# The last three partial sums of a routed-expert layer: added by TensorE into PSUM instead of by GpSimd and VectorE

## The chip, the core and the metric

One NeuronCore of a Trainium2 chip runs the whole program. The metric is device time in microseconds; the median of three runs of the kernel before is 761.06 us (760.05 to 761.91). One further execution was taken with the hardware profiler; its rows are the only source of durations here.

## What is computed

Two layers in a row on 4 x 256 tokens of width 256, each with its input added and a layer norm behind it. The first is a state-space block. The second holds an attention and a feed-forward part with 16 routed experts (4 of them for each token) and shared experts. Only the end of the second is touched:

```python
def _layernorm(x, axis=-1, eps=1e-05):
    m = jnp.mean(x, axis=axis, keepdims=True)
    v = jnp.var(x, axis=axis, keepdims=True)
    return (x - m) / jnp.sqrt(v + eps)
...
    routed = jnp.einsum('te,teh->th', wfull, down)
...
    return hid + (routed + shared).reshape(b, s, h)
...
x = _layernorm(x + _L0_ffn_ref(x, ...), axis=-1)
```

## The kernel before

The 1024 tokens lie as 8 tiles of 128 tokens (TT = 8) on 128 partitions, each token with 256 float32 values. Five engines run five instruction streams written out by hand; the only order between them is that of semaphores, and each engine takes its own instructions strictly in the order in which they stand.

In the last stage the tokens, sorted by expert, go through in 47 blocks of 128. For each block TensorE makes the expert's matmuls, ScalarE writes the weighted result to a tile y, and GpSimd starts an indirect transfer (L1874) that adds the rows to one of three sums in DRAM. Block b goes to sum b % 3, so that three such transfers can be under way. Sum 0 already holds the residual, the attention output and the shared experts; sums 1 and 2 begin at zero.

After the last block the three sums come back. SyncE's queue waits for the transfers into sum 2 and loads it into accb[:, 1], then sum 0 into hid, then sum 1 into accb[:, 0] (L1823); each sum comes in four pieces of two tiles, called pairs here (pair 0 is tiles 0 and 1). Every pair has a semaphore: ld_e[0] to ld_e[3] count the pairs of sums 2 and 0 together, ld_e[4] to ld_e[7] those of sum 1. These are older semaphores used again, and a listing of the order names them m_ld_chan, m_ld_x0, m_ld_x0b, m_ld_x1 (0 to 3) and m_ld_w0, m_ld_w1, m_ld_w2, m_ld_wx (4 to 7); acc_summed appears as m_ld_wdt.

GpSimd then adds sum 2 to hid pair by pair (L1884, 128x512 each), and VectorE adds sum 1 tile by tile (L2394, 128x256) inside the layer norm (the function `layernorm`, L1036). The layer norm runs in three parts: tiles 0 to 3, 4 and 5, 6 and 7 (LN_PARTS). For each part VectorE adds, takes the statistics (L1042) and aggregates them (L1045, L1047); ScalarE takes the square root (L2178); VectorE makes the reciprocal and one Newton step (L1065 to L1076) and the shift (L1052); for the first two parts ScalarE scales the tiles (L2183), for the last one VectorE does (L1056). SyncE's queue stores a tile once it is scaled (L1835).

PSUM has 8 banks of 512 float32 values for each partition (`ps`). Blocks use all of banks 0 to 7 in turn; the last block's down projection lies in bank 6.

Of the kernel before, what the change touches and what calls it, by code (L numbers as in the profile page):

```python
# [10 lines left out]
ALU = mybir.AluOpType  # L11
ACT = mybir.ActivationFunctionType
# [5 lines left out]
TT = T // P  # L18
# [16 lines left out]
NE, EI, TOPK, NSH = 16, 176, 4, 2  # L35
# [1000 lines left out]
def layernorm(nc, dve, src, dst, keep, ready, st, ag, sq, rc, nw, shift, ln, parts):  # L1036

    bn, stats = keep["bn"], keep["stats"]
    for part, (first, stop) in enumerate(parts):
        for i in range(first, stop):  # L1040
            ready(i)
            nc.vector.bn_stats(bn[:, i, :], src[:, i, :]).then_inc(st, 1)  # L1042
            if i > first:
                dve.wait_ge(st, i)
                nc.vector.bn_aggr(stats[:, i - 1, 0:2], bn[:, i - 1, :]).then_inc(ag, 1)  # L1045
        dve.wait_ge(st, stop)
        nc.vector.bn_aggr(stats[:, stop - 1, 0:2], bn[:, stop - 1, :]).then_inc(ag, 1)  # L1047
        dve.wait_ge(ag, stop)
        of = stats[:, first:stop, :]
        inverse_root(nc, dve, of, 1, LN_EPS, sq, rc, nw, part)  # L1050
        if part < len(parts) - 1:
            nc.vector.scalar_tensor_tensor(out=of[:, :, 4], in0=of[:, :, 0], scalar=-1.0, in1=of[:, :, 3],  # L1052
                                           op0=ALU.mult, op1=ALU.mult).then_inc(shift, 1)
        else:
            for i in range(first, stop):
                nc.vector.tensor_scalar(dst[:, i, :], src[:, i, :], stats[:, i, 0:1], stats[:, i, 3:4],  # L1056
                                        ALU.subtract, ALU.mult).then_inc(ln, 1)


def inverse_root(nc, dve, stats, col, eps, sq, rc, nw, before=0):  # L1060


    r0, n0 = 2 * before, 4 * before
    v, r, t, w = stats[:, :, col], stats[:, :, 3], stats[:, :, 4], stats[:, :, 5]
    nc.vector.tensor_scalar(w, v, eps, None, ALU.add).then_inc(nw, 1)  # L1065
    dve.wait_ge(sq, before + 1)
    nc.vector.reciprocal(r, stats[:, :, 2]).then_inc(rc, 1)
    dve.wait_ge(rc, r0 + 1)
    dve.wait_ge(nw, n0 + 1)
    nc.vector.tensor_tensor(t, r, r, ALU.mult).then_inc(nw, 1)  # L1070
    dve.wait_ge(nw, n0 + 2)
    nc.vector.tensor_tensor(t, t, w, ALU.mult).then_inc(rc, 1)
    dve.wait_ge(rc, r0 + 2)
    nc.vector.tensor_scalar(t, t, -0.5, 1.5, ALU.mult, ALU.add).then_inc(nw, 1)
    dve.wait_ge(nw, n0 + 3)
    nc.vector.tensor_tensor(r, r, t, ALU.mult).then_inc(nw, 1)  # L1076
    dve.wait_ge(nw, n0 + 4)
# [615 lines left out]
def expert_block(nc, ctx, d, keep, ps, space, xn, after, out):  # L1693
# [4 lines left out]
    def sem(name):  # L1698
        return ctx.enter_context(nc.semaphore(f"e_{name}"))

    x1, hid, ident, raw, gate_raw = (keep[k] for k in ("x1", "hid", "ident", "raw", "gate"))
# [8 lines left out]
    stats = keep["stats"]  # L1710

    sq_done, log_done, root, mean_sq = sem("squares"), sem("log"), sem("root"), sem("mean_sq")
# [11 lines left out]
    ld_e, LD0 = keep["ld_scan"][:TT], 16  # L1724
    acc_summed, stored = keep["ld_scan"][TT:]
# [8 lines left out]
    st, ag, sq, rc, nw = (sem(n) for n in ("stat", "aggr", "sqrt", "rec", "newton"))  # L1734
    shift, scaled_out, ln = sem("shift"), sem("scaled_out"), sem("ln")
# [4 lines left out]
    gu_ready, silu_done, am_done, G0 = g_ready, sg_done, aw_done, N_SH  # L1740
    at_ready, ath_done, atl_done = u_ready, ah_done, al_done
    y_ready, y_done, Y0 = dn_ready, dn_free, TT
    sum_done, SUM0 = mean_sq, 2
    LN_PARTS = ((0, 4), (4, 6), (6, 8))
    EARLY = 8
    LATE = ((8, 9), (10, 11, 12), (13, 14), (15,))
# [24 lines left out]
        return {0: (1,), 1: (2,), 2: (3, 4)}.get(b, (b + 2,) if b + 2 < BLOCKS else ())  # L1771

    RANKS = ps[:, 5, 0:TT * NE].rearrange("p (t e) -> p t e", e=NE)
    TOTALS = ps[:, 5, TT * NE:(TT + 1) * NE]

    def last_added(k):
# [61 lines left out]
    def gpsimd(pool):  # L1838
        pool.wait_ge(gh_done, 1)
        nc.gpsimd.tensor_tensor(gate[1][:], gate_raw[:], gate[0][:].bitcast(F32), ALU.subtract).then_inc(gl_done, 1)  # L1840

        def rest(k, cols, high, low):
            pool.wait_ge(high, k + 1)
            nc.gpsimd.tensor_tensor(w[1][:, k, cols], raw[:, k, cols], w[0][:, k, cols].bitcast(F32),
                                    ALU.subtract).then_inc(low, 1)

        def low_expert(e):
            pool.wait_ge(eh_done, e + 1)
            rest_of_expert(nc.gpsimd, e, el_pool)

        for k in range(SH_TILES):
            rest(k, slice(0, 2 * D), wh_done, w_done)
        pool.wait_ge(scaled, TT)
        nc.gpsimd.iota(space.token_of, [[P, TT], [0, 1]], base=0, channel_multiplier=1).then_inc(tokens_made, 1)
        for i in range(TT):
            nc.gpsimd.tensor_tensor(hid[:, i, :], hid[:, i, :], x1[:, i, :], ALU.add).then_inc(x_added, 1)
        for k in range(SH_TILES):
            rest(k, slice(2 * D, 3 * D), dh_done, d_done)
        low_expert(0)
        pool.wait_ge(tokens_made, 1)  # L1860
        pool.wait_ge(keep["filled"], 16 * (1 + ACCS))
        pool.wait_ge(routed, 1)
        for j in reversed(range(TOPK)):
            for i in range(TT):
                nc.gpsimd.indirect_dma_start(out=xs, out_offset=bass.IndirectOffsetOnAxis(  # L1865
                    ap=space.idx[:, i, j:j + 1], axis=0), in_=xrow[:, i, :], in_offset=None).then_inc(sent[j], 16)

        def add_block(b):
            k = b % ACCS
            pool.wait_ge(y_done, Y0 + b + 1)  # L1870
            if b >= ACCS:
                pool.wait_ge(added[k], 16 * (b // ACCS))
            token = xg[:, b % X_BUFS, AT_TOKEN:AT_TOKEN + 1].bitcast(mybir.dt.int32)
            nc.gpsimd.indirect_dma_start(out=acc[k],  # L1874
                                         out_offset=bass.IndirectOffsetOnAxis(ap=token, axis=0),
                                         in_=y[:, b % Y_BUFS, :], in_offset=None, compute_op=ALU.add
                                         ).then_inc(added[k], 16)

        pool.wait_ge(stored, LD0 + 16)
        for b in range(BLOCKS):  # L1880
            add_block(b)
        for i in range(0, TT, 2):
            pool.wait_ge(ld_e[i // 2], LD0 + 16 * (NE // TT + 2))
            nc.gpsimd.tensor_tensor(hid[:, i:i + 2, :], hid[:, i:i + 2, :], space.accb[:, 1, i:i + 2, :], ALU.add  # L1884
                                    ).then_inc(acc_summed, 1)

    def tensor(pe):
        def turn(half):
# [150 lines left out]
        down_block(BLOCKS - 2)  # L2039
        down_block(BLOCKS - 1)  # L2040

    def scalar(act):
        act.wait_ge(keep["made"], 3)
        act.wait_ge(keep["ld_small"], 32)
# [131 lines left out]
        for part, tiles in enumerate(LN_PARTS):  # L2176
            act.wait_ge(ag, tiles[1])
            nc.scalar.activation(stats[:, tiles[0]:tiles[1], 2], stats[:, tiles[0]:tiles[1], 1], ACT.Sqrt,  # L2178
                                 bias=keep["eps"][:, 0:1]).then_inc(sq, 1)
            if part < len(LN_PARTS) - 1:  # L2180
                act.wait_ge(shift, part + 1)
                for i in range(*tiles):
                    nc.scalar.activation(hid[:, i, :], hid[:, i, :], ACT.Identity, bias=stats[:, i, 4:5],  # L2183
                                         scale=stats[:, i, 3:4]).then_inc(scaled_out, 1)

    def vector(dve):
# [71 lines left out]
        def token_slots():  # L2258
            over, nblk, ends, starts, slots, mx = (space.over, space.nblk, space.ends, space.starts, space.slots,
                                                   space.mx)  # L2260
            dve.wait_ge(rank_ready, 1)
            chain(nc.vector.tensor_tensor(over[:], TOTALS.rearrange("p (e a) -> p e a", a=1).to_broadcast([P, NE, TT]),
                                          space.over_at.rearrange("p (a k) -> p a k", a=1).to_broadcast([P, NE, TT]),
# [6 lines left out]
                out=slots[:], in0=starts[:].rearrange("p (a e) -> p a e", a=1).to_broadcast([P, TT, NE]),  # L2270
                scalar=float(P), in1=RANKS, op0=ALU.mult, op1=ALU.add))
            chain(nc.vector.scalar_tensor_tensor(out=mslot, in0=slots[:], scalar=1.0, in1=chosen_f, op0=ALU.add,
# [116 lines left out]

        def last_adds(i):  # L2390
            if i % 2 == 0:
                dve.wait_ge(ld_e[TT // 2 + i // 2], LD0 + 16 * (NE // TT + 1))
                dve.wait_ge(acc_summed, LD0 + i // 2 + 1)
            nc.vector.tensor_tensor(hid[:, i, :], hid[:, i, :], space.accb[:, 0, i, :], ALU.add  # L2394
                                    ).then_inc(sum_done, 1)
            dve.wait_ge(sum_done, SUM0 + i + 1)

        layernorm(nc, dve, hid, hid, keep, last_adds, st, ag, sq, rc, nw, shift, ln, LN_PARTS)

    return sync, gpsimd, tensor, scalar, vector  # L2400

# [151 lines left out]
```

## Time and profile before

| | |
|---|---|
| median of three runs | 761.06 us (760.05 to 761.91) |
| the profiled execution, whole time | 763.43 us |
| the profiled execution, span from first to last instruction | 761.7 us |
| mean granted TensorE clock over the span | 0.941 of full speed |
| busy: TensorE, VectorE, ScalarE, GpSimd | 663.9, 554.6, 468.9, 408.6 us |
| TensorE's last matmul of the program ends at | 731.9 us |
| loads of the three sums issued | 734.3, 736.2 and 740.7 us (sums 2, 0, 1) |
| layer norm on VectorE, first add to last scaling | 745.5 to 759.2 us |

The span holds all instructions; the whole time is 1.7 us longer than the span. A duration is that of an instruction's own record. Matmul records overlap their successors, so that what a row of matmuls costs is the distance from start to start, plus one duration at the end. The granted clock is the share of TensorE's full 2.4 GHz that it was given in a stretch; 0.50 is 1.2 GHz.

### The profile page before, as it was taken

What the parts mean: (1) busy time and instruction counts of PE and PEld (TensorE: products, weight loads), DVE (VectorE), ACT (ScalarE), POOL (GpSimd) and SP (SyncE); (2) the same over time, 40 slices, a digit from 0 to 9 for tenths busy, and PEclk for the clock granted to TensorE, in tenths of its full rate; (3) what the DMA queues carried; (4) which work ended last, traced back from release to release, by engine and by line L of the source; (5) the groups of instructions that cost most, each with busy time, mean ns of one, the idle gap of its engine ahead of it and who ended that gap; (6) DMA issues with size and microseconds to landing.
All of it is one profiled execution on the core that took longest, in us unless ns stands there. A gap on an engine that the chain in (4) does not pass through costs nothing.

```text
span 761.7 us, 12421 instructions
## 1 busy us (share of the span) xinstructions
PE 663.9 (87%) x3733; PEld 518.4 (68%) x3733; DVE 554.6 (73%) x1330; ACT 468.9 (62%) x1088; POOL 408.6 (54%) x350
## 2 busy tenths in 40 slices
PE   6996899999989999999999999998996147999940
PEld 3444455545645888898889898997876137999930
DVE  2689989998899677757784888487667456555516
ACT  4699868777767367736772777366565044666632
POOL 1006999999779854323341443223265744777642
PEclk9998999999999999999999999999999558999975
DMA  8042344334231201000000002950062954777773
GB/s 323 24 77 74 107 125 97 119 89 117 78 97 56 84 24 33 29 28 29 29 29 28 28 29 92 320 189 22 2 262 80 375 174 65 132 129 132 129 150 119
DMA packets 47655, 78.52 MB, mean 103 GB/s; under 512 B 4816, under 2 KB 31056, under 8 KB 47472
## 3 DMA queue, kind: packets, MB, share of 16 engines
q1 hardware_dynamic: 39152, 66.68, 28.3%
q0 software_dynamic: 8304, 10.90, 8.7%
q8 instruction: 28, 0.46, 0.2%
q10 hardware_dynamic: 144, 0.26, 0.1%
q14 instruction: 27, 0.22, 0.1%
HBM read 55.25 MB, written 22.57 MB: 102 GB/s over the span
## 4 chain that ended last, share of the span: by engine, by line
PE 42%; issue 19%; DVE 14%; POOL 13%; ACT 5%; DMA 5%; SPq 0%; POOLq 0%; DVEq 0%; ACTq 0%
PE ps L599 8%; PE ps L2004 5%; PE ps L1084 4%; POOL a_p L1220 4%; PE ps L1086 4%; PE ps L1085 4%; POOL m_ring L456 3%; DMA raw<-xs 3%; PE ps L2024 3%; PE ps L548 3%; DVE m_ring L953 3%; POOL a_wl L1214 3%; PE ps L504 2%; PE ps L557 2%; POOL acc L1874 2%
## 5 line engine op out<-in xcount | busy, mean ns | idle before, releaser
L1220 POOL TENSOR_TENSOR a_p<-a_p,a_rs 128x128 f32<-128x128 f32 x124 | 59.0, 507 | 164.6 <-DVE a_rs L1567 164.6
L599 PE MATMUL ps<-m_ring,ident 128*128 128x512 f32 x256 | 120.7, 599 | 5.5 <-POOL m_ring L456 5.4
L448 POOL TENSOR_TENSOR m_ring<-m_du,m_b_sb 128x1024 f32<-128x1024 f32 x31 | 73.2, 2361 | 60.0 <-DVE m_ring L940 60.0
L456 POOL TENSOR_TENSOR m_ring<-m_ring,m_c_sb 128x1024 f32<-128x1024 f32 x40 | 94.3, 2363 | 15.2 <-DVE m_ring L953 13.7
L1874 POOL DMA_INDIRECT acc<-e_y,raw x47 | 73.2, 1557 | 43.0 <-ACT e_y L2157 40.9
L599 PEld LDWEIGHTS ps<-m_ring,ident 128*128 128x128 f32 x256 | 46.7, 190 | 49.8 <-issue 37.1
L1456 ACT ACTIVATE a_p<-a_p,a_nmax 128x128 f32<-128x128 f32 (+1 forms) x128 | 57.0, 447 | 37.4 <-DVE a_nmax L1560 37.2
L953 DVE TENSOR_TENSOR_SCAN m_ring<-m_first,ps 128x1024 f32<-128x1024 f32 x32 | 72.8, 2275 | 6.6 <-ACT ps L802 4.5
L2004 PE MATMUL ps<-e_moe,e_xt 128*128 x282 | 60.6, 353 | 15.9 <-DVE e_moe L1763 11.6
L953 DVE TENSOR_TENSOR_SCAN m_ring<-ps,m_ring 128x1024 f32<-128x1024 f32 x32 | 72.7, 2272 | 0.1
L802 ACT ACTIVATE ps<-m_delta,m_negA 128x510 f32<-128x510 f32 x64 | 41.5, 680 | 35.5 <-DVE m_ring L953 35.5
L2004 PEld LDWEIGHTS ps<-e_moe,e_xt 128*128 128x128 f32 x282 | 47.4, 200 | 17.7 <-issue 17.7
L1084 PE MATMUL ps<-a_rowsh,a_wh 128*128 128x512 f32 x128 | 52.2, 408 | 0.0
L1086 PE MATMUL ps<-a_rowsh,a_wl 128*128 128x512 f32 x128 | 50.6, 396 | 0.0
L1085 PE MATMUL ps<-a_rowsl,a_wh 128*128 128x512 f32 x128 | 50.5, 394 | 0.0
L2024 PE MATMUL ps<-e_moe,e_at 88*128 x282 | 46.3, 301 | 0.1
L1865 POOL DMA_INDIRECT xs<-e_xrow,rest x32 | 33.4, 1045 | 19.0 <-DVE rest L2277 9.5
L802 ACT ACTIVATE m_first<-m_delta,m_negA 128x510 f32<-128x510 f32 x64 | 42.2, 706 | 0.0
L504 PE MATMUL ps<-m_first 128*128 128x512 f32 x80 | 36.7, 620 | 5.7 <-DMA m_first<-in_xT 5.7
L1448 ACT ACTIVATE a_qh<-ps 128x512 fp32r<-128x512 f32 x32 | 19.0, 593 | 36.6 <-PE ps L1086 36.0
L1464 ACT ACTIVATE a_pT<-ps 128x384 fp32r<-128x384 f32 x64 | 30.1, 499 | 18.2 <-PE ps L1299 18.2
L1214 POOL TENSOR_TENSOR a_wl<-raw,a_wh 128x1024 fp32r<-128x1024 f32 (+1 forms) x16 | 31.8, 1989 | 11.6 <-ACT a_wh L1444 11.6
(277 smaller groups left out, 2026.4 us busy)
## 6 DMA issues: line engine op xcount, KB each, us to landing
raw<-in_attn_w SPq DMA_DIRECT2D x20, 512.0 KB, 3.4
m_c_sb<-bc SPq DMA_DIRECT2D x40, 256.0 KB, 3.5
e_raw<-in_moe_w SPq DMA_DIRECT2D x16, 608.0 KB, 7.7
m_b_sb<-bc SPq DMA_DIRECT2D x32, 256.0 KB, 4.1
xs<-raw SPq DMA_DIRECT2D x1, 6791.5 KB, 26.1
raw<-xs SPq DMA_DIRECT2D x47, 144.5 KB, 2.6
acc<-raw SPq DMA_DIRECT2D x2, 1152.0 KB, 20.8
e_accb<-acc SPq DMA_DIRECT2D x8, 256.0 KB, 5.2
```

The lines of the kernel that those rows point to most:

```text
L448: nc.gpsimd.tensor_tensor(split(slot(n)), du[:, pair_of(ph):pair_of(ph) + 2, halves(ph)], b_sb[:, k % B_BUFS:k % B_BUFS + 1, :].to_broadca ...
L456: nc.gpsimd.tensor_tensor(split(slot(n)), split(slot(n)), c_sb[:, k % C_BUFS:k % C_BUFS + 1, :].to_broadcast([P, 2, HALF]), ALU.mult).then ...
L599: nc.tensor.matmul(ps[:, Y_BANK + c, :], ident[:, :], slot(n)[:, c * HALF:(c + 1) * HALF], start=False, stop=False, skip_group_check=True) ...
L802: e = nc.scalar.activation(decay_of(n)[:, c * HALF:(c + 1) * HALF].rearrange("p (b t) -> p b t", b=2)[:, :, 1:], delta[:, pair_of(ph) + c, ...
L953: nc.vector.tensor_tensor_scan(slot(n), decay_of(n), unit_in, 0.0, ALU.mult, ALU.add).then_inc(scan_done, 1)
L1084: nc.tensor.matmul(out, lh, rh, start=start, stop=False, skip_group_check=True)
L1085: nc.tensor.matmul(out, lh, rl, start=False, stop=False, skip_group_check=True)
L1086: return nc.tensor.matmul(out, ll, rh, start=False, stop=stop, skip_group_check=True)
L1220: nc.gpsimd.tensor_tensor(p[:, b, cols], p[:, b, cols], rs[:, b, t:t + 1].to_broadcast([P, count]), ALU.mult).then_inc(norm_done, 1)
L1874: nc.gpsimd.indirect_dma_start(out=acc[k], out_offset=bass.IndirectOffsetOnAxis(ap=token, axis=0), in_=y[:, b % Y_BUFS, :], in_offset=None ...
L2004: mm = nc.tensor.matmul(ps[:, b % 2, 0:2 * EI], xt[part][:, b % 2, c * P:(c + 1) * P], of_expert(b, low + c * 2 * EI, 2 * EI), start=(c + ...
L2024: mm = nc.tensor.matmul(ps[:, 6 + b % 2, 0:D], at[part][0:HI2, b % 2, c * P:(c + 1) * P], of_expert(b, low + EW1 + c * D, D)[0:HI2, :], st ...
```

## The change

The four adds of GpSimd and the eight of VectorE go. TensorE gets twelve matmuls behind its last block, with the 128x128 float32 identity as the fixed operand and a pair of tiles (128x512 float32) as the moving one: eight that put accb[:, 1] and hid of pairs 0 to 3 into PSUM banks 0 to 3 and then four that add accb[:, 0]. Each of the last four counts acc_summed up by one. The layer norm's source is no longer hid but those banks (SUMS), in the statistics, in ScalarE's scaling and in VectorE's; the scaled result still goes to hid and from there to the output. Loads and stores are as before.

```diff
@@ -1740,7 +1740,6 @@
     gu_ready, silu_done, am_done, G0 = g_ready, sg_done, aw_done, N_SH
     at_ready, ath_done, atl_done = u_ready, ah_done, al_done
     y_ready, y_done, Y0 = dn_ready, dn_free, TT
-    sum_done, SUM0 = mean_sq, 2
     LN_PARTS = ((0, 4), (4, 6), (6, 8))
     EARLY = 8
     LATE = ((8, 9), (10, 11, 12), (13, 14), (15,))
@@ -1771,6 +1770,7 @@
         return {0: (1,), 1: (2,), 2: (3, 4)}.get(b, (b + 2,) if b + 2 < BLOCKS else ())
 
     RANKS = ps[:, 5, 0:TT * NE].rearrange("p (t e) -> p t e", e=NE)
+    SUMS = ps[:, 0:4, :].rearrange("p b (h d) -> p (b h) d", h=2)
     TOTALS = ps[:, 5, TT * NE:(TT + 1) * NE]
 
     def last_added(k):
@@ -1879,10 +1879,6 @@
         pool.wait_ge(stored, LD0 + 16)
         for b in range(BLOCKS):
             add_block(b)
-        for i in range(0, TT, 2):
-            pool.wait_ge(ld_e[i // 2], LD0 + 16 * (NE // TT + 2))
-            nc.gpsimd.tensor_tensor(hid[:, i:i + 2, :], hid[:, i:i + 2, :], space.accb[:, 1, i:i + 2, :], ALU.add
-                                    ).then_inc(acc_summed, 1)
 
     def tensor(pe):
         def turn(half):
@@ -2038,6 +2034,18 @@
         turn_act(BLOCKS - 1)
         down_block(BLOCKS - 2)
         down_block(BLOCKS - 1)
+
+        def sum_pair(i, rows, first, last):
+            return nc.tensor.matmul(ps[:, i // 2, :], ident[:], rows[:, i:i + 2, :].rearrange("p i d -> p (i d)"),
+                                    start=first, stop=last, skip_group_check=True)
+
+        for i in range(0, TT, 2):
+            pe.wait_ge(ld_e[i // 2], LD0 + 16 * (NE // TT + 2))
+            sum_pair(i, space.accb[:, 1], True, False)
+            sum_pair(i, hid, False, False)
+        for i in range(0, TT, 2):
+            pe.wait_ge(ld_e[TT // 2 + i // 2], LD0 + 16 * (NE // TT + 1))
+            sum_pair(i, space.accb[:, 0], False, True).then_inc(acc_summed, 1)
 
     def scalar(act):
         act.wait_ge(keep["made"], 3)
@@ -2180,7 +2188,7 @@
             if part < len(LN_PARTS) - 1:
                 act.wait_ge(shift, part + 1)
                 for i in range(*tiles):
-                    nc.scalar.activation(hid[:, i, :], hid[:, i, :], ACT.Identity, bias=stats[:, i, 4:5],
+                    nc.scalar.activation(hid[:, i, :], SUMS[:, i, :], ACT.Identity, bias=stats[:, i, 4:5],
                                          scale=stats[:, i, 3:4]).then_inc(scaled_out, 1)
 
     def vector(dve):
@@ -2389,13 +2397,9 @@
 
         def last_adds(i):
             if i % 2 == 0:
-                dve.wait_ge(ld_e[TT // 2 + i // 2], LD0 + 16 * (NE // TT + 1))
                 dve.wait_ge(acc_summed, LD0 + i // 2 + 1)
-            nc.vector.tensor_tensor(hid[:, i, :], hid[:, i, :], space.accb[:, 0, i, :], ALU.add
-                                    ).then_inc(sum_done, 1)
-            dve.wait_ge(sum_done, SUM0 + i + 1)
-
-        layernorm(nc, dve, hid, hid, keep, last_adds, st, ag, sq, rc, nw, shift, ln, LN_PARTS)
+
+        layernorm(nc, dve, SUMS, hid, keep, last_adds, st, ag, sq, rc, nw, shift, ln, LN_PARTS)
 
     return sync, gpsimd, tensor, scalar, vector
 
```

On TensorE, the end of the instruction stream before (L2024 is the last block's down projection; ISA rows set the address of an expert's weights):

```order
L2024 ISA
L2024 MATMUL ps<-e_moe,e_at 128x256
L2024 ISA
L2024 MATMUL ps<-e_moe,e_at 128x256 x2
L2453 UNCONDITIONAL_BRANCH
```

The same end now, with the semaphores for which each row waits:

```order
L2020 MATMUL ps<-e_moe,e_at 128x256 x2
L2039 MATMUL ps<-e_accb,ident 128x512 [waits m_ld_chan]
L2039 MATMUL ps<-hid,ident 128x512
...
L2039 MATMUL ps<-e_accb,ident 128x512 [waits m_ld_w0]
L2039 MATMUL ps<-e_accb,ident 128x512 [waits m_ld_w1]
L2039 MATMUL ps<-e_accb,ident 128x512 [waits m_ld_w2]
L2039 MATMUL ps<-e_accb,ident 128x512 [waits m_ld_wx]
L2457 UNCONDITIONAL_BRANCH
```

Twelve matmuls stand where the stream ended; the rows left out are the pairs 1 to 3 of the first eight, and a matmul on sum 1 of any pair stands behind all eight.

On VectorE, the beginning of the layer norm before (L2373 is the last block's work):

```order
L2373 TENSOR_TENSOR e_at1<-ps,e_at0 88x256 [waits e_ah_done] x2
L2394 TENSOR_TENSOR hid<-hid,e_accb 128x256 [waits m_ld_wdt,m_ld_w0]
L1042 BN_STATS bn<-hid 128x6 [waits e_mean_sq]
L2394 TENSOR_TENSOR hid<-hid,e_accb 128x256
L1042 BN_STATS bn<-hid 128x6 [waits e_mean_sq]
L1045 BN_AGGR stats<-bn 128x2 [waits e_stat]
```

And now:

```order
L2381 TENSOR_TENSOR e_at1<-ps,e_at0 88x256 [waits e_ah_done] x2
L1042 BN_STATS bn<-ps 128x6 [waits m_ld_wdt]
L1042 BN_STATS bn<-ps 128x6
L1045 BN_AGGR stats<-bn 128x2 [waits e_stat]
L1042 BN_STATS bn<-ps 128x6 [waits m_ld_wdt]
L1045 BN_AGGR stats<-bn 128x2 [waits e_stat]
```

The adds are gone, the statistics read PSUM, and the wait for the loads has become a wait for TensorE's count of finished pairs.

## Rows read from the trace of the kernel before

**Rows 1.** The page's first line.

```profile
span 761.7 us, 12421 instructions
```

**Rows 2.** Windows: stretch, length, busy us (count) by engine, clock, DMA.

```profile
core 0: us, PE busy (x) PEld busy (x) DVE busy (x) ACT busy (x) POOL busy (x), PEclk, DMA share, GB/s
731.90:742.50 10.60, 0.03 (x1) 0.00 (x0) 0.00 (x0) 1.76 (x2) 3.29 (x3) 0.57 0.84 214
742.50:747.70 5.20, 0.00 (x0) 0.00 (x0) 2.19 (x3) 0.00 (x0) 5.09 (x4) 0.50 0.77 244
```

**Rows 3.** Timeline 734 to 746: start, us, engine, line, [idle before <-releaser].

```profile
736.23 2.65 SPq L1823 DMA_DIRECT2D hid<-acc  x4
740.67 1.90 SPq L1823 DMA_DIRECT2D e_accb<-acc  x4
742.51 5.09 POOL L1884 TENSOR_TENSOR hid<-hid,e_accb 128x512 f32<-128x512 f32 x4 [6.71 <-DMA hid<-acc]
745.47 1.01 DVE L2394 TENSOR_TENSOR hid<-hid,e_accb 128x256 f32<-128x256 f32 x1 [14.67 <-DMA e_accb<-acc]
```

**Rows 4.** Timeline 748 to 751: the end of the layer norm's first statistics.

```profile
748.35 0.39 DVE L2394 TENSOR_TENSOR hid<-hid,e_accb 128x256 f32<-128x256 f32 x1
749.63 0.43 DVE L1042 BATCH_NORM_STATS2 bn<-hid 128x6 f32<-128x256 f32 x1
749.97 0.17 DVE L1045 BATCH_NORM_AGGREGATE stats<-bn 128x2 f32<-128x6 f32 x1
750.31 0.30 ACT L2178 ACTIVATE stats<-stats,eps 128x4 f32<-128x4 f32 x1 [16.05 <-DVE stats L1047]
```

**Rows 5.** TensorE, one line in narrow windows: count, ns min/median/max, first to last start.

```profile
L504 PE MATMUL ps<-m_first x2: 1061/1126/1192, 5.7 to 6.7; 128*128 128x512 f32 x2
L504 PE MATMUL ps<-m_first x3: 1061/1061/1061, 6.7 to 8.4; 128*128 128x512 f32 x3
L504 PE MATMUL ps<-m_first x3: 592/593/831, 9.3 to 10.4; 128*128 128x512 f32 x3
L599 PE MATMUL ps<-m_ring,ident x6: 592/592/592, 99.7 to 101.8; 128*128 128x512 f32 x6
```

**Rows 6.** Groups by line and shape, TensorE: busy us, mean ns | idle before.

```profile
L599 PE MATMUL ps<-m_ring,ident 128*128 128x512 f32 x256 | 120.7, 599 | 5.5 <-POOL m_ring L456 5.4
```

**Rows 7.** Windows again, where TensorE takes up work after a pause.

```profile
622.20:626.90 4.70, 4.68 (x18) 4.17 (x18) 0.76 (x2) 1.52 (x4) 0.00 (x0) 0.50 0.87 288
631.10:634.40 3.30, 3.26 (x13) 3.15 (x14) 0.93 (x3) 0.70 (x2) 0.00 (x0) 0.50 0.15 45
634.00:636.00 2.00, 2.00 (x16) 1.96 (x15) 0.42 (x1) 1.30 (x3) 0.44 (x1) 0.90 0.00 0
```

**Rows 8.** Timeline 751 to 759: the later parts of the layer norm.

```profile
751.67 0.17 DVE L1052 SCALAR_TENSOR_TENSOR stats<-stats 128x4 f32<-128x4 f32 x1
751.87 2.08 ACT L2183 ACTIVATE hid<-hid,stats 128x256 f32<-128x256 f32 x4 [1.26 <-DVE stats L1052]
753.85 0.28 ACT L2178 ACTIVATE stats<-stats,eps 128x2 f32<-128x2 f32 x1
755.17 0.17 DVE L1052 SCALAR_TENSOR_TENSOR stats<-stats 128x2 f32<-128x2 f32 x1
757.17 0.30 ACT L2178 ACTIVATE stats<-stats,eps 128x2 f32<-128x2 f32 x1 [0.71 <-DVE stats L1047]
758.51 0.73 DVE L1056 TENSOR_SCALAR hid<-hid,stats 128x256 f32<-128x256 f32 x2
```

**Rows 9.** Groups by line and shape: reads of PSUM and of SBUF, 256 wide.

```profile
L969 DVE BATCH_NORM_STATS2 bn<-ps 128x6 f32<-128x256 f32 x4 | 1.6, 408 | 2.8 <-PE ps L603 2.8
L2157 ACT ACTIVATE e_y<-ps,rest 128x256 f32<-128x256 f32 x47 | 22.3, 475 | 17.3 <-PE ps L2024 16.2 <-DMA acc<-e_y,raw 1.1
L2183 ACT ACTIVATE hid<-hid,stats 128x256 f32<-128x256 f32 x6 | 3.2, 590 | 2.5 <-DVE stats L1052 2.5
```

**Rows 10.** Timeline of TensorE 585.8 to 587.8: single-pass matmuls, 256 wide, full clock.

```profile
585.77 0.28 PE L1084 MATMUL ps<-e_wh,e_ah 128*128 128x256 f32 x1
...
587.77 0.28 PE L1086 MATMUL ps<-e_wh,e_al 128*128 128x256 f32 x1
```

## The prediction

> **What bounds the kernel now.** I read four views, in this order. First the windows around the end [rows 2]: from 731.9 us, when TensorE has done its last matmul, to the end of the span at 761.7 [rows 1], TensorE does nothing (0.03 us), and its granted clock is down to 0.50 from 742.5 on. The change fills this idle engine, so the stretch after 731.9 is the only one that can move. Then the timeline of the loads [rows 3]: the end of the kernel is a chain of transfers up to 745.5 and then of VectorE. Sum 0 is issued to hid at 736.2; GpSimd has waited for it when it begins at 742.51, and adds four pairs in 5.09 us, back to back, so all later pairs had landed in time. Sum 1 is issued at 740.67, and VectorE, idle for 14.67 us, is released by it at 745.47. Third, the first part of the layer norm [rows 4]: the add of tile 2 begins at 748.35, the statistics of tile 3 at 749.63, and ScalarE's square root for tiles 0 to 3 at 750.31. I call that 750.31 the **start of the roots**; all of the tail hangs on it. Fourth, that tail [rows 8]: square roots at 750.31, 753.85 and 757.17, last scaling at 758.51, then the last stores.
>
> So of the 30 us, the part that the change can shorten is 745.47 to 750.31 (4.84 us), and the adds in the two later parts. What it may lengthen is the same stretch, since TensorE now has to be done first.
>
> **Part 1, removed: GpSimd's and VectorE's adds.** GpSimd's 5.09 us lie beside the loads of sum 1; only their end (747.6) reaches into VectorE's time, and its effect is in the numbers above: VectorE's first add takes 1.01 us [rows 3], the third 0.39 [rows 4], which is the only visible price of the two working at once. Removing VectorE's adds is worth time only once the sums come without delay, so I count it below, part by part.
>
> **Part 2, added: twelve matmuls.** Price of one. The same form, identity fixed and 128x512 float32 moving, is in the trace: `sum_y` at L599, called twice for each of 64 units, so 128 matmuls, and the profile has 256 records of them [rows 6]; each matmul is two records. Six such records start from 99.7 to 101.8 us: 0.42 to 0.43 us from start to start at full clock, 0.592 us to the end of the last [rows 5]. At half clock the records of L504, of the same width, show it: the first to the second start 1.0 us, then 6.7 to 8.4 in two steps, 0.85 us each, and 1.06 us to the end [rows 5]. A matmul so costs 0.85 us at full and 1.7 us at half clock.
>
> When they start. The first waits for pair 0 of sums 2 and 0 together, as GpSimd did: 742.5. The third sum cannot be used before all eight of the first matmuls are done, because TensorE takes its stream in order: behind the twelfth stands nothing but the end of its program, but VectorE's statistics wait for the count, ScalarE's root for them, and the stores for both. GpSimd's and SyncE's queues keep their order; nothing is moved past a transfer.
>
> At what clock. TensorE has then been idle for 10.6 us and stands at 0.50 [rows 2]. How soon does it rise? Three stretches bound it. At the program's start TensorE begins at 5.7, and the record from 9.3 is the first shorter one (0.83 us, then 0.593) [rows 5]: about 4 us. (The clock column reads 1.00 there; I go by the spacing.) The nearly unbroken work from 631.1 is still at 0.50 up to 634.4, and at 0.90 as a mean of the next 2 us: 3.3 us. And from 622.2 to 626.9 TensorE was busy for 4.68 of 4.70 us and was given 0.50 throughout [rows 7]: over 4.7 us, without a rise. I take 4.5 us, that is 747.0, because the new work starts at any moment, as those three did, and two of the three are 4 us or more.
>
> The sum. Records start at 742.5, 743.5, 744.35, 745.2, 746.05, 746.9 (half clock), the seventh at about 747.35, and then every 0.427 us. The first eight matmuls are 16 records, pair 0 needs 18, pair 1 needs 20. Record 20 starts at 747.35 + 13 x 0.427 = 752.9 and ends at **753.5**. At that time VectorE has the statistics of tiles 0 and 1. Then 0.05 us to its start, 0.43 for tile 2 and the aggregate behind it, and from the statistics of tile 3 to the root 750.31 - 749.63 = 0.68 [rows 4]: 754.7. Against 750.31 the start of the roots comes **4.4 us later**. The clock's price in this: each us of half clock more or less is worth 0.5 us.
>
> **Part 3, what is given back behind it.** In the second part the adds of tiles 4 and 5 go. But ScalarE's four scalings end just before its second root: 751.87 + 4 x 0.5 = 753.85, and the root starts at 753.85 [rows 8]. So VectorE's gain is held up by ScalarE, and what is gained is only what ScalarE gains by reading PSUM: 475 ns against 590 [rows 9] a scaling of which the distance may shrink by nothing or by 0.11 us. Four of them: 0 to 0.44, I take 0.2. In the third part the adds of tiles 6 and 7 go: from the second shift (755.17) to the third root it was 2.00 us; without adds it is 0.08 to the first statistics, 0.34 to the second (749.63 to 749.97 [rows 4]), 0.68 to the root, so 1.1: 0.9 saved, and ScalarE's two scalings, done 1.1 us after the shift plus their 0.2 start, allow 0.85 of it. Together **1.05 us** back, with bounds of 0.85 and 1.3.
>
> **Part 4, the reads of PSUM.** Statistics from PSUM took 408 ns (L969 [rows 9]), 430 from SBUF in this layer norm [rows 4]: nothing, bounds -0.1 and +0.1 over the path. The last two scalings took 0.73 us for 0.41 each from SBUF [rows 8], 0.32 from start to start; that is no faster than the statistics' 0.34, so I take nothing for them either. The Trainium skill, "VectorE: DVE Perf Modes", section "Why PSUM operands drop a tier", says that a float32 source in PSUM loses the mode that reads two elements at once through both SBUF ports. Had the two scalings run in that mode, they would cost up to 0.7 us more, and the sum would be +4.0 in place of +3.35; the 0.32 us beside 0.34 speak against it.
>
> **Sum.** 4.4 - 1.05 = **+3.35 us**: the profiled execution would be 763.43 + 3.35 = 766.8, its span 765.0. It stood 2.4 us above the median of the three runs, which I take as a matter of that execution, so the forecast is 761.06 + 3.35 = **764.4 us**. About 0.2% or 1.5 us is what a measurement of this kernel can tell from no change.
>
> **The rivals.** (1) *The sums arrive as if the clock were full at once.* Then 19 records of 0.427 and 0.592 behind them: pair 1 at 751.2, roots at 752.4, +2.1, less 1.05: +1.0, 762.1 us, within 0.2%. For it: the idle TensorE costs nothing up to 742.5. Against it: the granted 0.50 in 742.5 to 747.7 [rows 2] and 1.06 us records after each pause.
>
> (2) *The clock does not rise in these 20 us.* The 24 records all take 0.85: record 20 starts at 742.5 + 1.0 + 18 x 0.853 = 758.9 and ends at 759.9, the roots start at 761.1, +10.8, less 1.05: +9.7, 770.8 us. For it: 622.2 to 626.9. Against it: at the program's start, with these very records, and at 634.4 it did rise. The Trainium skill, "TensorE: Matmul & The Clock Gate", section "Seeing it yourself", has a caveat that the clock was seen held down for over 50 us; no row here shows that under unbroken work.
>
> (3) *Faster: the sums wait for the load of sum 1, not for TensorE.* TensorE need not be fast, only fast enough: the gain is over 1.5 us if pair 1 is complete by 748.7 (the root then at 749.86, less 1.05). This asks for ten matmuls in 6.2 us, 0.62 us each, where float32 takes 0.85 at full clock. It is decided by whether a matmul with the identity is one pass: single-pass records of 256 columns start 2.0/17 = 0.118 us apart at full clock [rows 10], twice that for 512, twice again at half clock: 0.47, ten by 747.2 us with 0.3 for the last to end 747.5, roots at 748.7, -1.6 less 1.05: -2.65, 758.4 us. Against it: two records for each matmul of the same form [rows 6]. The Trainium skill, "FP8 and Floating Point Precision", section "TensorE Precision Notes", names a reduced float32 that is read in one go beside a true one of four passes; by it the kernel's operands, plain float32, are of the second kind, and the rows agree.
>
> **How the numbers follow.** Forecast 0.70 (764.4; by itself 763.5 to 766.5, from a rise after 3.3 to 6.8 us and bounds of part 3), rival 1 0.14, rival 2 0.10, rival 3 0.06. The range goes from rival 1's 762.0 up to 768.0, which takes in a rise that comes only after some 10 us (+6) and the runs' spread of 0.9; it leaves out rivals 2 and 3, and little else. Slower: 0.70 + 0.10 = 0.80; within 0.2%: 0.14; faster: 0.06.
>
> **What would show it.** In the profile after: 24 records on TensorE from 742.5 on, the first five or six 1.06 us long, later ones 0.59; VectorE's first statistics not at 746.5 but near 752.7, waiting for TensorE; the first root near 754.7; the second root 3.3 to 3.5 us behind the first and the third 2.4 to 2.5 behind the second (before: 3.54 and 3.32). If the statistics wait for a transfer instead, rival 3 is right; if records stay at 1.06 us to the last, rival 2; if they start at 0.59, rival 1. The prediction is wrong as a whole if loads land at other times than in [rows 3], since nothing in the change asks them to.

## The result, and the profile after

The changed kernel takes 766.38 us (median of four runs, 766.08 to 768.57), the one before 760.55 us (four runs, 759.37 to 761.91): a ratio of 1.0066, with a 95% interval of 1.0043 to 1.0088 (the two medians by themselves stand 1.0077 apart, inside that interval). It is slower, as forecast, and the time lies in the range. The forecast of the added time was 3.35 us; this comparison says 5.0 (3.3 to 6.7), a second one with more runs (below) 2.9 (1.5 to 4.4).

The profiled execution took 768.57 us, with a span of 766.8. The timeline of its end, to be held against [rows 3, 4]:

```profile
738.88 2.31 SPq L1823 DMA_DIRECT2D hid<-acc  x4
743.27 1.90 SPq L1823 DMA_DIRECT2D e_accb<-acc  x4
744.72 2.07 PE L2039 MATMUL ps<-e_accb,ident 128*128 128x512 f32 x2 [10.09 <-DMA hid<-acc]
...
746.59 1.79 PE L2039 MATMUL ps<-hid,ident 128*128 128x512 f32 x2
...
748.22 1.02 PE L2039 MATMUL ps<-e_accb,ident 128*128 128x512 f32 x2
...
753.37 3.60 PE L2039 MATMUL ps<-e_accb,ident 128*128 128x512 f32 x8
...
754.43 0.76 DVE L1042 BATCH_NORM_STATS2 bn<-ps 128x6 f32<-128x256 f32 x2 [20.95 <-PE ps L2039]
...
755.72 0.40 DVE L1042 BATCH_NORM_STATS2 bn<-ps 128x6 f32<-128x256 f32 x1
...
756.37 0.30 ACT L2186 ACTIVATE stats<-stats,eps 128x4 f32<-128x4 f32 x1 [19.38 <-DVE stats L1047]
```

TensorE is released by sum 0, as GpSimd was, here at 744.72. Its first eight matmuls fill the time to 753.37, though sum 1, issued at 743.27, should have been there by about 748.1 (in [rows 3] it was in use 4.8 us after its issue); VectorE's first statistics wait 20.95 us and are released by TensorE, no longer by a load. The first root comes at 756.37. The windows of the same stretch (the columns are those of [rows 2]) show the clock's rise: half for 3.28 us, and by the mean of 0.97 about 0.1 us more, 3.4 us in all:

```profile
744.72:748.00 3.28, 3.28 (x4) 1.50 (x5) 0.00 (x0) 0.00 (x0) 0.00 (x0) 0.50 1.10 355
748.00:750.00 2.00, 2.00 (x6) 0.82 (x5) 0.00 (x0) 0.00 (x0) 0.00 (x0) 0.97 0.45 146
```

The rest of the tail, against [rows 8]:

```profile
757.93 1.93 ACT L2191 ACTIVATE hid<-ps,stats 128x256 f32<-128x256 f32 x4 [1.26 <-DVE stats L1052]
...
759.74 0.31 ACT L2186 ACTIVATE stats<-stats,eps 128x2 f32<-128x2 f32 x1
...
762.19 0.29 ACT L2186 ACTIVATE stats<-stats,eps 128x2 f32<-128x2 f32 x1
...
763.51 0.99 DVE L1056 TENSOR_SCALAR hid<-ps,stats 128x256 f32<-128x256 f32 x2
```

And groups by line and shape, against [rows 6, 9]: sixteen and eight records, 24 in all, and the reads of PSUM.

```profile
L2039 PE MATMUL ps<-e_accb,ident 128*128 128x512 f32 x16 | 8.7, 660 | 10.1 <-DMA hid<-acc 10.1
L2039 PE MATMUL ps<-hid,ident 128*128 128x512 f32 x8 | 4.9, 694 | 0.0
...
L1042 DVE BATCH_NORM_STATS2 bn<-ps 128x6 f32<-128x256 f32 x8 | 3.1, 419 | 21.0 <-PE ps L2039 21.0
L2191 ACT ACTIVATE hid<-ps,stats 128x256 f32<-128x256 f32 x6 | 3.0, 562 | 2.5 <-DVE stats L1052 2.5
```

All runs below are read by the same three marks: when the first instruction that needs sum 0 starts (GpSimd's add before, TensorE's matmul since), when the first root starts, and where the span ends. The last two columns count from the first mark, so that what went on ahead of sum 0 is left out. Each row is one profiled execution.

| kernel | sum 0 in use | first root | span | to the root | to the end |
|---|---|---|---|---|---|
| before | 742.51 | 750.31 | 761.7 | 7.80 | 19.2 |
| after | 744.72 | 756.37 | 766.8 | 11.65 | 22.1 |
| before again | 741.25 | 749.04 | 760.4 | 7.79 | 19.15 |
| after again | 742.35 | 754.38 | 764.8 | 12.03 | 22.45 |
| before, unused matmuls | 744.83 | 752.62 | 764.0 | 7.79 | 19.2 |
| after, clock kept | 743.85 | 753.82 | 764.3 | 9.97 | 20.45 |
| after, by pairs | 744.30 | 752.25 | 762.7 | 7.95 | 18.4 |
| after, by pairs, clock kept | 741.77 | 748.30 | 758.8 | 6.53 | 17.0 |
| after, half the columns | 743.66 | 752.63 | 763.1 | 8.97 | 19.4 |
| after, by arrival | 743.10 | 748.90 | 759.4 | 5.80 | 16.3 |

In the first pair of profiles the end costs 22.1 - 19.2 = 2.9 us, and another 2.2 us lie ahead of it (744.72 against 742.51), in code that the change leaves alone. Where those belong was the first question.

### The profile page after: what moved, and what is told of

The parts are those of the page before. It is cut to its first block, busy times and chain, and to the rows that moved or that the text cites. A ratio compares the mean times of both kernels' runs of the same rounds, so it can differ in the third digit from the quotient of the medians.

```text
span 766.8 us, 12453 instructions
## 1 busy us (share of the span) xinstructions
PE 678.5 (88%) x3757; PEld 526.1 (69%) x3757; DVE 552.2 (72%) x1322; ACT 468.2 (61%) x1088; POOL 405.0 (53%) x346
## 4 chain that ended last, share of the span: by engine, by line
PE 30%; issue 15%; DVE 9%; POOL 8%; DMA 5%; ACT 4%; SPq 1%; POOLq 0%; DVEq 0%; ACTq 0%
PE ps L2000 5%; PE ps L1084 4%; PE ps L1086 4%; POOL a_p L1220 4%; PE ps L1085 4%; PE ps L2020 3%; POOL a_wl L1214 3%; PE ps L599 2%; DMA acc<-e_y,raw 2%; DMA raw<-xs 2%; PE ps L1299 2%; POOL acc L1874 1%; DVE e_moe L1762 1%; PE ps L2039 1%; ACT a_p L1456 1%
## 5 line engine op out<-in xcount | busy, mean ns | idle before, releaser
L2020 PEld LDWEIGHTS ps<-e_moe,e_at 88*128 88x128 f32 x282 | 37.7, 195 | 0.6 <-issue 0.6
```

Of the source, the lines that this page charges most:

```text
L2020: mm = nc.tensor.matmul(ps[:, 6 + b % 2, 0:D], at[part][0:HI2, b % 2, c * P:(c + 1) * P], of_expert(b, low + EW1 + c * D, D)[0:HI2, :], st ...
```

## Experiments

**Before again.** No edit.

> The kernel before, unchanged, as a control for the others of this call. Two theories of the +5 us that the change cost, of which its profile shows only 2.9 us behind the landing of sum 0 (19.2 us from there to the end of the span before, 22.1 us now) and 2.2 us ahead of it, in code that the change does not touch. A: the 2.2 us are chance of the profiled execution. B: they belong to the changed program. Both expect of this run 1.000 of the kernel before, within 0.002.

Measured: 0.9991 (0.9972 to 1.0009), as both theories expect. Its marks:

```profile
741.25 5.09 POOL L1884 TENSOR_TENSOR hid<-hid,e_accb 128x512 f32<-128x512 f32 x4 [6.51 <-DMA hid<-acc]
...
749.04 0.30 ACT L2178 ACTIVATE stats<-stats,eps 128x4 f32<-128x4 f32 x1 [15.94 <-DVE stats L1047]
```

**After again.** No edit.

> The changed kernel again, with more rounds. A (only the tail counts): +2.9 us, a ratio near 1.004. B (something ahead of the tail comes with the change): +5 us, near 1.0066. In either case TensorE's first sum begins about 3.3 us before its clock rises, and the first root about 11.6 us after it.

Measured: 1.0038 (1.0019 to 1.0057), 2.9 us. Its timeline, and the windows on both sides of the clock's rise, here 4.2 us after the start, where 3.3 was expected:

```profile
742.35 2.07 PE L2039 MATMUL ps<-e_accb,ident 128*128 128x512 f32 x2 [10.95 <-DMA hid<-acc]
...
754.38 0.30 ACT L2186 ACTIVATE stats<-stats,eps 128x4 f32<-128x4 f32 x1 [20.62 <-DVE stats L1047]
```

```profile
742.35:746.50 4.15, 4.15 (x5) 1.83 (x6) 0.00 (x0) 0.00 (x0) 0.00 (x0) 0.50 0.83 271
746.50:748.00 1.50, 1.50 (x5) 0.62 (x4) 0.00 (x0) 0.00 (x0) 0.00 (x0) 0.98 0.01 5
```

The tail is 3.3 us longer than in the control above (22.45 less 19.15), and the measured time 2.9 us longer (1.5 to 4.4): the tail accounts for the change's price, and the interval leaves out B's 1.0066. In this profile sum 0 was in use at 742.35, about where it was before the change.

**Unused matmuls in the kernel before.**

```diff
+        for i in range(12):
+            nc.tensor.matmul(ps[:, i % 4, :], ident[:], keep["x1"][:, 0:2, :].rearrange("p i d -> p (i d)"),
+                             start=True, stop=True, skip_group_check=True)
```

> The kernel before, adds on GpSimd and VectorE as they were, with twelve float32 matmuls behind TensorE's last block whose results nobody uses (identity and 128x512 of an old tile). They run at once, from 732 to about 743, while the loads are under way. A: nothing waits for them, ratio 1.000, within 0.002. B (a longer TensorE program, or an active TensorE, moves what lies ahead of or beside it): 1.003, with sum 0 landing some 2 us later.

Measured: 1.0007 (0.9987 to 1.0027). The timeline of its end:

```profile
733.86 10.47 PE L2042 MATMUL ps<-x,ident 128*128 128x512 f32 x24
...
744.83 5.09 POOL L1884 TENSOR_TENSOR hid<-hid,e_accb 128x512 f32<-128x512 f32 x4 [6.90 <-DMA hid<-acc]
...
752.62 0.30 ACT L2181 ACTIVATE stats<-stats,eps 128x4 f32<-128x4 f32 x1 [16.32 <-DVE stats L1047]
```

Twelve matmuls that nobody waits for cost nothing that can be measured, and the tail is the old one. In this one profile sum 0 came late, as B had it; but the runs' interval ends below B's 1.003, and in the changed kernel's second profile, with as many matmuls more, sum 0 came at 742.35. So B is not borne out. Sum 0 is in use from 741.25 to 744.83 over all these profiles, with the change and without; the 2.2 us of the first pair of profiles lie within that spread. ScalarE's timeline shows where that pair parts, some 500 us ahead of the sums; first the kernel before, then the changed one:

```profile
217.86 0.19 ACT L821 ACTIVATE norm<-norm 128x8 f32<-128x8 f32 x1
...
244.65 0.69 ACT L203 ACTIVATE a_rowsh<-ps,ln 128x512 fp32r<-128x512 f32 x1 [2.92 <-PE ps L197]
```

```profile
218.00 0.19 ACT L821 ACTIVATE norm<-norm 128x8 f32<-128x8 f32 x1
...
248.44 0.69 ACT L203 ACTIVATE a_rowsh<-ps,ln 128x512 fp32r<-128x512 f32 x1 [3.63 <-PE ps L197]
```

The two are 0.14 us apart at the first mark and 3.8 us at the second; 2.2 us of it are left at sum 0. The changed kernel's second profile goes through the same stretch in 26.8 us (217.65 to 244.43), as the kernel before does in its three profiles. Of the seven profiles of the changed kernel and its versions three take 26.8 us there and four 28.2 to 30.5. So few cannot say whether the delay comes more often with the change; the times of the runs, taken together under **Sum** below, speak against it. Why it comes stays open.

**After, with the clock kept up.** The same twelve unused matmuls, in the changed kernel, ahead of the sums:

```diff
+        for _ in range(12):
+            nc.tensor.matmul(ps[:, 4, :], ident[:], keep["x1"][:, 0:2, :].rearrange("p i d -> p (i d)"),
+                             start=True, stop=True, skip_group_check=True)
         for i in range(0, TT, 2):
             pe.wait_ge(ld_e[i // 2], LD0 + 16 * (NE // TT + 2))
```

> The changed kernel with twelve unused float32 matmuls of the same size between TensorE's last block and the sums, so that its clock is still full when sum 0 lands (about 10.3 us of work into a pause of 10.1 us). If half clock is what the sums pay at their start, 3.3 us at half clock are worth 1.65 us: from the landing of sum 0 to the end 20.4 us in place of 22.1, 1.6 us less time than the changed kernel. If the clock is not on the path, no change. If the unused matmuls end after the landing, what they overhang is lost again.

Measured: 1.0010 (0.9988 to 1.0032), and 20.45 us to the end where 20.4 was expected.

```profile
732.73 10.46 PE L2043 MATMUL ps<-x,ident 128*128 128x512 f32 x24
...
743.85 1.13 PE L2039 MATMUL ps<-e_accb,ident 128*128 128x512 f32 x2 [0.66 <-DMA hid<-acc]
...
753.82 0.30 ACT L2189 ACTIVATE stats<-stats,eps 128x4 f32<-128x4 f32 x1 [18.52 <-DVE stats L1047]
```

This is rival 1 made true: with a full clock from the start the change costs 1.3 us of tail, forecast as 1.0, and is no longer to be told from no change. Half clock at the start is worth 1.6 to 2.0 us (22.1 and 22.45 less 20.45), and it is not the whole loss. These are readings of single profiles; the intervals of the runs' times, with the clock kept up and without, overlap.

**After, by pairs.** The twelve matmuls in another order:

```diff
-        for i in range(0, TT, 2):
-            pe.wait_ge(ld_e[i // 2], LD0 + 16 * (NE // TT + 2))
-            sum_pair(i, space.accb[:, 1], True, False)
-            sum_pair(i, hid, False, False)
-        for i in range(0, TT, 2):
-            pe.wait_ge(ld_e[TT // 2 + i // 2], LD0 + 16 * (NE // TT + 1))
-            sum_pair(i, space.accb[:, 0], False, True).then_inc(acc_summed, 1)
+        for group in ((0, 2), (4,), (6,)):
+            for i in group:
+                pe.wait_ge(ld_e[i // 2], LD0 + 16 * (NE // TT + 2))
+                sum_pair(i, space.accb[:, 1], True, False)
+                sum_pair(i, hid, False, False)
+            for i in group:
+                pe.wait_ge(ld_e[TT // 2 + i // 2], LD0 + 16 * (NE // TT + 1))
+                sum_pair(i, space.accb[:, 0], False, True).then_inc(acc_summed, 1)
```

> The changed kernel with the twelve matmuls in another order: sums 2, 0 and 1 of pairs 0 and 1 first, then of pair 2, then of pair 3. The root of the first part needs pairs 0 and 1 alone, so 12 records stand ahead of it and no longer 20. If TensorE's row of matmuls is what the first part waits for, the first root comes about 8.8 us after the landing of sum 0 (11.65 to 12.0 in the changed kernel), and landing to end takes 19.1 to 19.4 us, as in the kernel before (19.2): ratio 1.000. If the landing of sum 1 were the bound, the root would stay where it is relative to that landing and nothing be gained.

Measured: 1.0005 (0.9987 to 1.0024). The root came 7.95 us after sum 0, earlier than the 8.8 expected, and the end after 18.4 us where 19.1 to 19.4 was expected; the clock rose after 2.9 us:

```profile
744.30 2.07 PE L2039 MATMUL ps<-e_accb,ident 128*128 128x512 f32 x2 [11.11 <-DMA hid<-acc]
...
752.25 0.30 ACT L2187 ACTIVATE stats<-stats,eps 128x4 f32<-128x4 f32 x1 [16.60 <-DVE stats L1047]
```

```profile
744.30:747.10 2.80, 2.80 (x4) 1.24 (x5) 0.00 (x0) 0.00 (x0) 0.00 (x0) 0.50 1.06 349
747.10:749.00 1.90, 1.90 (x6) 0.94 (x5) 0.00 (x0) 0.00 (x0) 0.00 (x0) 0.98 0.27 90
```

The same work in the same number of matmuls, with 12 records ahead of the first root in place of 20, takes 3.7 us off that root, of which the earlier rise is some 0.25: TensorE's row was what the first part waited for.

**After, by pairs, with the clock kept up.** Both edits.

> The same order, with twelve unused float32 matmuls ahead, which keep the clock full up to the landing of sum 0. Twelve records at 0.427 us: pairs 0 and 1 complete 5.3 us after the landing, the first root at 6.5, landing to end 16.9 us, so 2.3 us less than the kernel before: ratio 0.997. If more than the matmuls' price held the roots up, less is gained.

Measured: 0.9968 (0.9946 to 0.9991). The root 6.53 us after sum 0 (6.5 expected), 17.0 us to the end (16.9 expected):

```profile
741.77 1.13 PE L2039 MATMUL ps<-e_accb,ident 128*128 128x512 f32 x2
...
748.30 0.30 ACT L2190 ACTIVATE stats<-stats,eps 128x4 f32<-128x4 f32 x1 [14.34 <-DVE stats L1047]
```

**After, with half the columns.**

```diff
-            return nc.tensor.matmul(ps[:, i // 2, :], ident[:], rows[:, i:i + 2, :].rearrange("p i d -> p (i d)"),
+            return nc.tensor.matmul(ps[:, i // 2, 0:D], ident[:], rows[:, i, :],
```

> The changed kernel with the sums of the first tile of each pair alone: every matmul has 256 columns and not 512, the odd tiles' sums are left out (their banks hold old values, the layer norm goes over them all the same). Number of matmuls, waits and order are as in the changed kernel. If the price of the columns is the term: records half as far apart, first root about 8 us after the landing of sum 0, landing to end 18.4 us, 3.7 us less than the changed kernel, ratio 0.999 to the one before. If a fixed price for a matmul or for the handing over from TensorE to VectorE were the term, hardly any change.

Measured: 1.0010 (0.9982 to 1.0038), where 0.999 was expected. The root came after 8.97 us, not 8.0. TensorE's records in two windows, and the clock on both sides of its rise:

```profile
L2039 PE MATMUL ps<-e_accb,ident x6: 634/634/634, 744.2 to 748.9; 128*128 128x256 f32 x6
...
L2039 PE MATMUL ps<-e_accb,ident x9: 379/379/554, 749.4 to 751.7; 128*128 128x256 f32 x9
```

```profile
743.66:749.60 5.94, 5.94 (x14) 4.78 (x15) 0.00 (x0) 0.00 (x0) 0.00 (x0) 0.50 0.80 255
749.60:752.10 2.50, 2.48 (x11) 1.81 (x10) 1.28 (x6) 0.00 (x0) 0.00 (x0) 0.98 0.00 0
```

At half clock 14 records start in 5.94 us, 0.42 us each, half of the 0.85 for twice the columns: the columns are the price, as expected. What missed is mainly the clock: TensorE had no pause, yet was given 0.50 for 5.9 us. Had it risen after 4.5 us, as the prediction took, the root would have come some 0.7 us sooner. The loss of the changed kernel almost goes all the same: 19.4 us to the end, where 18.4 was expected and the kernel before has 19.2. The runs' times alone do not show it, as the interval overlaps that of the changed kernel (1.0019 to 1.0057); the tail and the records do.

**After, by arrival.** Sum 0 gets four semaphores of its own, so that sum 2 is added when it lands; seven unused matmuls stand ahead:

```diff
+        for _ in range(7):
+            nc.tensor.matmul(ps[:, 4, :], ident[:], keep["x1"][:, 0:2, :].rearrange("p i d -> p (i d)"), ...)
+        for i in range(0, TT, 2):
+            pe.wait_ge(ld_e[i // 2], LD0 + 16 * (NE // TT + 1))
+            sum_pair(i, space.accb[:, 1], True, False)
+        for group in ((0, 2), (4,), (6,)):
+            for i in group:
+                pe.wait_ge(ld_sum0[i // 2], 2 + 16)
+                sum_pair(i, hid, False, False)
...
```

> A version that should beat both: sum 2 is added as soon as it lands, with a wait of its own, behind seven unused matmuls (6.0 us) that keep the clock up to then; then sums 0 and 1 of pairs 0 and 1, then of 2, then of 3. Ahead of the first root there are then four matmuls after the landing of sum 0, and the last two of them wait for sum 1 (3 us behind sum 0): pairs 0 and 1 complete at 4.9 us, root at 6.0, landing to end 16.4 us, 2.8 us less than the kernel before: ratio 0.9964. If the clock falls between the pieces of sum 2 and sum 0, 1.5 us of that are lost.

Measured: 0.9960 (0.9939 to 0.9981), 3.0 us less than the kernel before. TensorE in its timeline, and the first root:

```profile
738.72 1.98 PE L2041 MATMUL ps<-e_accb,ident 128*128 128x512 f32 x4 [0.69 <-DMA e_accb<-acc]
...
743.10 1.88 PE L2041 MATMUL ps<-hid,ident 128*128 128x512 f32 x4
...
745.80 1.98 PE L2041 MATMUL ps<-e_accb,ident 128*128 128x512 f32 x4 [0.82 <-DMA e_accb<-acc]
...
748.90 0.30 ACT L2194 ACTIVATE stats<-stats,eps 128x4 f32<-128x4 f32 x1 [14.58 <-DVE stats L1047]
```

Now TensorE waits for sum 1 (0.82 us), and the root comes 3.1 us behind that landing; before, it came 4.84 us behind. Of TensorE's row only the two matmuls on sum 1 are left between that landing and the first root. In this profile TensorE comes to sum 0 straight from the last pieces of sum 2, so the mark at 743.10 can lie a little behind the landing of sum 0. This version and the one by pairs with the clock kept up beat both kernels; their intervals overlap, so that which is the faster stays open.

## Why the prediction was right or wrong

**What waits for what: right.** VectorE's first statistics wait for TensorE, and a matmul on sum 1 stands behind all eight others. The order by pairs shows that the queue ahead of pairs 0 and 1 is the cause: with a shorter one, and half clock at the start all the same, the time is not to be told from that of the kernel before. The prediction named loads at other times than in [rows 3] as a sign that it is wrong as a whole. Sum 0 was in use 2.2 us later in the first profile, but it moved by up to 3.6 us without the change too, so this sign tells nothing; the distances from sum 0 on do.

**Price and count of the matmuls: right.** 24 records; from 748.22, the first of the short ones, the record pairs start 0.86 us apart, and the long ones at half clock 0.85 us each. Half the columns cost half.

**When the clock rises: mis-sized.** The sum took 4.5 us of half clock; the two profiles of the changed kernel show 3.4 and 4.2. So the first root came 3.85 and 4.24 us later (11.65 and 12.03 less 7.80 and 7.79) and not 4.4. At 0.5 us for each us, as put, the 1.1 and 0.3 us too many make 0.55 and 0.15 us, and that is what the roots' delays were overrated by (0.55 and 0.16). The forecast's own spread was 3.3 to 6.8 us; the four profiles in which the clock had to rise show 2.9, 3.4, 4.2 and 5.9, the first of them outside. The 6.8 stands in no row of the trace before (those give 3.3, about 4 and over 4.7), and with it and the bounds of part 3 the spread would end at 765.75 us (764.4 + 2.3 x 0.5 + 0.2), not at the 766.5 put down; the measured 766.38 lies between the two.

**What is given back: right in sum, by its parts.** From the first to the third root it was 6.86 us [rows 4, 8] and is 5.82 (756.37 to 762.19): 1.04 us back, 1.05 forecast. ScalarE did hold up the second root: 3.37 us behind the first, against 3.54. The third came 2.45 behind the second, against 3.32.

**Reads of PSUM: one step wrong.** Statistics cost what they did (419 ns as a mean from PSUM against 427 in the control), but the last two scalings, taken at no cost, went from 0.73 to 0.99 us. One alone takes 540 ns against 408, and its source is what changed; before and after:

```profile
L1056 DVE TENSOR_SCALAR hid<-hid,stats x2: 404/408/411, 758.5 to 758.8; 128x256 f32<-128x256 f32 x2
```

```profile
L1056 DVE TENSOR_SCALAR hid<-ps,stats x2: 535/540/544, 763.5 to 764.0; 128x256 f32<-128x256 f32 x2
```

That is the direction of the rule of the Trainium skill that the prediction weighed and set aside ("VectorE: DVE Perf Modes", "Why PSUM operands drop a tier"). The prediction's upper bound for it was 0.7 us for the two, and the rows say 0.26. From the start of these scalings to the end of the span it takes 3.3 us in place of 3.2: 0.1 us of it reaches the end, as the stores stand behind them.

**Sum.** 3.35 forecast. With the measured terms it is 3.85 - 1.04 + 0.1 = 2.9 and 4.24 - 1.04 + 0.1 = 3.3 us, which are the two tails; 2.9 us is also what the ratio with more runs says. The first comparison's 5.0 us is larger than the tails, and its interval begins at 3.3; the two intervals overlap between 1.0043 and 1.0057, and the tail of 3.3 us, 1.0043, lies at that edge. Over the six comparisons with more runs of the changed kernel and its versions, the measured difference less that of the tails lies between -0.5 and 1.2 us and is 0.04 us as a mean: nothing ahead of sum 0 shows that comes with the change. The absolute time was 766.4 where 764.4 stood. No step of the sum accounts for these 2 us. The time ahead of sum 0 differs by up to 3.6 us between the profiles, with and without the change, and the medians hold that too: the changed kernel took 766.4 and 766.0 us in the two comparisons, the kernel before 760.6 and 763.3. The forecast stood on 761.06; on 763.3 it would have been 766.6. What moved that base stays open, and that the time still fell inside the range is owed to the range's width.

**Rivals.** 1 (full clock at once) did not happen by itself, and is worth what was said when it is made to happen. 2 (no rise) is excluded by the windows; in no run did the clock stay down, the longest stretch at half being 5.9 us under unbroken work. The Trainium skill's caveat of a clock held down for over 50 us ("TensorE: Matmul & The Clock Gate", "Seeing it yourself") found no case here. 3 (the load of sum 1 as the bound) is false for the changed kernel and true for the version by arrival, by another way than the rival put: not by cheaper matmuls but by fewer behind the landing. The single-pass form itself was not tried.

## What to carry to other kernels

A TensorE that stands idle is not free capacity: its first work is done at the clock that idleness left it (half, after 10 us without work here), and adding in float32 on TensorE has a price by columns (0.85 us for 512 at full clock) that must be held against the adds of the elementwise engines. When work is handed to an in-order engine, write it in the order in which the consumer needs it and the inputs arrive; here that order was worth 3.7 us in the tail (22.1 to 18.4), more than the change cost, with the same instructions. And put durations against a mark inside the kernel (here the landing of sum 0), since what lies ahead of it moved by more than the effect.

## What had not been expected of the hardware

The clock's rise under unbroken work on TensorE came after 2.9, 3.4, 4.2 and 5.9 us in four profiles of almost the same stretch; an effect of 1 us in a short tail therefore differs from profile to profile. Once kept up, the clock also held through pauses of 0.6 to 0.8 us between pieces of the loads (the version by arrival was given full clock from 736 to 752). A float32 scaling of 128x256 on VectorE takes 540 ns with its source in PSUM and 408 from SBUF, while the statistics take about the same from both (419 and 427).
